# Negated maxima, scores scaled with the mask, and GpSimd's wide instructions issued graph by graph

**Profiler page.** One profiled execution on the slowest core, in us unless ns is written; L12 is line 12 of the kernel. 1 busy time (PEld: TensorE's weight loads), 2 busy tenths in 40 slices (PEclk: granted clock), 3 DMA queues, 4 the chain that ended last, 5 costly groups with the idle time before them and its releaser, 6 DMA issues.

```text
span 2275.9 us, 47439 instructions
## 1 busy us (share of the span) xinstructions
PE 2026.2 (89%) x16984; PEld 1512.2 (66%) x16984; DVE 1887.3 (83%) x3589; ACT 1562.6 (69%) x2994; POOL 845.8 (37%) x632
## 2 busy tenths in 40 slices
PE   5579999999999998999999999999999999999963
PEld 3356667677677676776667677677667777767632
DVE  3677899999989898898889889898889989888543
ACT  2367777777778776777787677778777777787521
POOL 2021344333434442344444243434433344344323
PEclk8799999999999999999999999999999999999986
DMA  3221112122221021222111122221111222111000
GB/s 102 72 54 36 45 31 55 43 57 57 57 57 43 30 56 43 56 56 57 42 37 49 43 56 56 57 56 43 31 47 51 57 57 56 43 40 36 15 10 19
DMA packets 103649, 108.61 MB, mean 48 GB/s; under 512 B 9824, under 2 KB 78432, under 8 KB 103456
## 3 DMA queue, kind: packets, MB, share of 16 engines
q1 hardware_dynamic: 102912, 104.90, 17.3%
q0 software_dynamic: 544, 0.80, 0.2%
HBM read 38.55 MB, written 16.78 MB: 24 GB/s over the span
## 4 chain that ended last, share of the span: by engine, by line
PE 56%; DVE 21%; ACT 13%; issue 7%; POOL 1%; DMA 0%; SPq 0%; DVEq 0%; POOLq 0%; ACTq 0%
PE ps L245 13%; PE ps L247 13%; PE ps L246 13%; PE ps L824 5%; PE ps L1122 5%; PE ps L1048 3%; DVE hid_l L252 3%; DVE nmax L685 3%; ACT area L490 3%; DVE xh L587 2%; PE ps L1102 2%; DVE rot_l L720 2%; DVE qk L666 2%; DVE st L574 1%; ACT L490 1%
## 5 line engine op out<-in xcount | busy, mean ns | idle before, releaser
L252 POOL TENSOR_TENSOR hid_l<-area,hid_h 128x512 f16<-128x512 f32 x128 | 148.7, 1162 | 748.7 <-ACT hid_h L513 748.7
L490 ACT ACTIVATE area<-area,nbias 128x128 f32<-128x128 f32 x1024 | 313.5, 392 | 1.0 <-DVE nbias L687 0.2
L245 PE MATMUL ps<-w_h,hid_h 128*128 128x256 f16 x1024 | 279.0, 272 | 2.7 <-DVE hid_l L252 1.6
L247 PE MATMUL ps<-w_h,hid_l 128*128 128x256 f16 x1024 | 279.1, 273 | 0.0
L246 PE MATMUL ps<-w_l,hid_h 128*128 128x256 f16 x1024 | 279.1, 273 | 0.0
L510 ACT ACTIVATE area<-ps,b_col 128x512 f32<-128x512 f32 x256 | 176.1, 688 | 83.5 <-PE ps L247 82.4
L680 DVE TENSOR_TENSOR area<-ps,biasA 128x1024 f32<-128x1024 f32 x128 | 155.6, 1216 | 66.1 <-PE ps L1041 66.0
L245 PE MATMUL ps<-rot_h,w_h 128*128 128x512 f16 x512 | 195.0, 381 | 12.7 <-DVE rot_l L720 11.2
L246 PE MATMUL ps<-rot_l,w_h 128*128 128x512 f16 x512 | 194.7, 380 | 0.0
L247 PE MATMUL ps<-rot_h,w_l 128*128 128x512 f16 x512 | 194.7, 380 | 0.0
L404 POOL TENSOR_TENSOR ve<-mv,eps_cols 128x4 f32<-128x4 f32 x128 | 26.7, 209 | 418.4 <-DVE mv L579 417.5
(11 more groups left out here) (180 smaller groups left out, 6330.8 us busy)
## 6 DMA issues: line engine op xcount, KB each, us to landing
qkS<-qk SPq DMA_DIRECT2D x384, 128.0 KB, 2.3
xin<-in_x SPq DMA_DIRECT2D x32, 512.0 KB, 3.8
adj_in<-in_adj SPq DMA_DIRECT2D x64, 256.0 KB, 3.8
out<-x SPq DMA_DIRECT2D x32, 512.0 KB, 3.0
area<-in_L_gnn_w SPq DMA_DIRECT2D x2, 1024.0 KB, 11.6
area<-in_L_gnn_Wc SPq DMA_DIRECT2D x2, 256.0 KB, 11.6
area<-in_L_gnn_wq SPq DMA_DIRECT2D x1, 256.0 KB, 3.5
area<-in_L_gnn_wk SPq DMA_DIRECT2D x1, 256.0 KB, 4.3
```

What stands on the lines that cost most here:

```text
L245: pe.matmul(dst, lh, rh, start=start, stop=False, **kw)
L247: return pe.matmul(dst, ll, rh, start=False, stop=stop, **kw)
L252: eng.tensor_tensor(hid_l[:, c % RING, :], hidden[:, c % 2, :], hid_h[:, c % RING, :], ALU.subtract).then_inc(done, 1)
L490: last = act.activation(sc[:, b % 2, h], sc[:, b % 2, h], ACT.Exp, bias=nbias[:, b, h:h + 1], scale=1.0 / QK_SCALE)
```

**Starting point.**

| | before |
|---|---|
| median of 3 runs | 2272.46 us (2272.21 to 2272.55) |
| profiled execution | 2277.72 us |
| span in the profile | 2275.9 us |
| TensorE matmul busy | 2026.2 us (89%) |
| VectorE busy | 1887.3 us (83%), 3589 instructions |
| ScalarE busy | 1562.6 us (69%) |
| GpSimd busy | 845.8 us (37%), 632 instructions |
| mean granted TensorE clock | 0.97 |
| chain that ended last | PE 56%, DVE 21%, ACT 13%, issue 7% |

**Computes.**

```python
# block 0: 8 heads of 32, hidden width 1024
q, k, v = heads(N(x) @ wq + bq), heads(N(x) @ wk + bk), heads(N(x) @ wv + bv)
bias = where(adj > 0, 0.1 * adj * adj, -inf)
attn = softmax(q @ k.T / sqrt(32) + bias)
x1 = x + (attn @ v) @ wo + bo
x2 = x1 + gelu(N(x1) @ w1 + b1) @ w2 + b2
# layers 0 and 1
for l in range(2):
    s = where(adj == 0, -1e10, (x @ Wq[l].T + bq[l]) @ (x @ Wk[l].T + bk[l]).T / sqrt(128))
    attn = where(adj == 0, 0, softmax(s))
    x = N(x + (attn @ x) @ Wc[l].T)
```

**Change tried.** Three things change in the instructions. The two reductions to a maximum write their result with the sign turned, so that the instruction behind each that negated it goes. The scores are scaled by 1 / QK_SCALE in the instruction that adds the mask, and the factor of 1024 on the probabilities, once part of the bias, is applied by ScalarE's copy and VectorE's subtraction behind the transposes. GpSimd's additions and products on 1024 columns become four instructions of 256 columns, one for each graph. TensorE's waits for a free PSUM bank are rewritten: in the loop each list gives one wait, on its first entry, where there were up to four.

```diff
-P_SCALE = math.log(1024.0)
+P_SCALE = 1024.0
...
-            def over_graphs(row):
-                return row.unsqueeze(1).broadcast_to([P, B, D])
+            def by_graph(dst, src, row, op, signal):
+
+                for b in range(B):
+                    last = pool.tensor_tensor(dst[:, b], src[:, b], row, op)
+                last.then_inc(signal, 1)
...
-                pool.tensor_tensor(dst, src, over_graphs(cg_row[:, l, :]), ALU.mult).then_inc(p_cg[l], 1)
+                by_graph(dst, src, cg_row[:, l, :], ALU.mult, p_cg[l])
                 need(pool, p_cg[l], g, 1, 1)
-                pool.tensor_tensor(dst, dst, over_graphs(cb_row[:, l, :]), ALU.add).then_inc(p_c[l], 1)
+                by_graph(dst, dst, cb_row[:, l, :], ALU.add, p_c[l])
...
-                        pool.tensor_tensor(cW, cW, over_graphs(cwb_row[:, :]), ALU.add)\
-                            .then_inc(p_cW, 1)
+                        by_graph(cW, cW, cwb_row[:, :], ALU.add, p_cW)
...
-                        pool.tensor_tensor(x1, x1, over_graphs(b2_row[:, :]), ALU.add).then_inc(p_x1b, 1)
+                        by_graph(x1, x1, b2_row[:, :], ALU.add, p_x1b)
...
-                        pool.tensor_tensor(xin[:, g[1]], xin[:, g[1]], over_graphs(bo_row[:, :]),
-                                           ALU.add).then_inc(p_xb, 1)
+                        by_graph(xin[:, g[1]], xin[:, g[1]], bo_row[:, :], ALU.add, p_xb)
...
-                        need(act, d_nb, g, B, b + 1)
+                        need(act, d_max, g, B, b + 1)
                         for h in range(H):
                             last = act.activation(sc[:, b % 2, h], sc[:, b % 2, h], ACT.Exp,
-                                                  bias=nbias[:, b, h:h + 1], scale=1.0 / QK_SCALE)
+                                                  bias=nmax[:, b, h:h + 1])
...
-                        act.copy(pT16[:, b % 2, 0], psA_heads).then_inc(a_PT, 1)
+                        act.activation(pT16[:, b % 2, 0], psA_heads, ACT.Copy, scale=P_SCALE).then_inc(a_PT, 1)
...
-                        dve.scalar_tensor_tensor(adj_f, adj_in[:, :, :], 0.1 * QK_SCALE, adj_in[:, :, :],
+                        dve.scalar_tensor_tensor(adj_f, adj_in[:, :, :], 0.1, adj_in[:, :, :],
...
-                        dve.tensor_tensor(sc[:, b % 2], psA_heads,
-                                          biasA[:, b].unsqueeze(1).broadcast_to([P, H, P]),
-                                          ALU.add).then_inc(d_S, 1)
+                        dve.scalar_tensor_tensor(sc[:, b % 2], psA_heads, 1.0 / QK_SCALE,
+                                                 biasA[:, b].unsqueeze(1).broadcast_to([P, H, P]),
+                                                 ALU.mult, ALU.add).then_inc(d_S, 1)
...
-                        dve.tensor_reduce(nmax[:, b, :], sc[:, b % 2], AX.X, ALU.max).then_inc(d_max, 1)
-                        need(dve, d_max, g, B, b + 1)
-                        dve.tensor_scalar(nbias[:, b, :], nmax[:, b, :], -1.0 / QK_SCALE, P_SCALE,
-                                          ALU.mult, ALU.add).then_inc(d_nb, 1)
+                        dve.tensor_reduce(nmax[:, b, :], sc[:, b % 2], AX.X, ALU.max, negate=True).then_inc(d_max, 1)
...
-                        dve.tensor_tensor(pT16[:, b % 2, 1], psA_heads, pT16[:, b % 2, 0], ALU.subtract)\
-                           .then_inc(d_PT, 1)
+                        dve.scalar_tensor_tensor(pT16[:, b % 2, 1], psA_heads, P_SCALE, pT16[:, b % 2, 0],
+                                                 ALU.mult, ALU.subtract).then_inc(d_PT, 1)
...
-                            dve.tensor_reduce(cneg[:, l], cs[:, l], AX.X, ALU.max).then_inc(d_cmax[l], 1)
-                            need(dve, d_cmax[l], g, 1, 1)
-                            dve.tensor_scalar(cmax[:, l], cneg[:, l], -1.0, None, ALU.mult).then_inc(d_cnb[l], 1)
+                            dve.tensor_reduce(cmax[:, l], cs[:, l], AX.X, ALU.max, negate=True).then_inc(d_cmax[l], 1)
...
+            def freed(g, *before):
+
+                pair, odd = g
+                for signal, behind, per, k in before:
+                    if not isinstance(pair, int):
+                        pe.wait_ge(signal, pair * (2 * per) + ((odd - behind) * per + k))
+                        return
+                    group = 2 * pair + odd - behind
+                    if 0 <= group < NG:
+                        pe.wait_ge(signal, group * per + k)
+                        return
...
                     elif step == "C0.q":
-                        need(pe, d_cT[0], g, 1, 1)
-                        if isinstance(it, int):
-                            need(pe, d_xT, g, 1, 4)
-                            need(pe, d_cy[1], g, 1, -1)
+                        freed(g, (d_cT[0], 0, 1, 1))
```

More of the change, by code:

```diff
@@ L153, in graph_blocks @@
         nmax = sb("nmax", [P, B, H])
-        nbias = sb("nbias", [P, B, H])
         rec = sb("rec", [P, B, H])
@@ L159, in graph_blocks @@
         cmax, csum, crec, cscale = (sb(n, [P, L, B]) for n in ("cmax", "csum", "crec", "cscale"))
-        cneg = sb("cneg", [P, L, B])
         ps = ctx.enter_context(nc.psum_tensor("ps", [P, 8, 512], F32))
@@ L209, in graph_blocks @@
         d_mt, d_mA, d_mC = sem("d_mt"), sem("d_mA"), sem("d_mC")
-        d_S, d_max, d_nb = sem("d_S"), sem("d_max"), sem("d_nb")
+        d_S, d_max = sem("d_S"), sem("d_max")
         d_PT, d_rec, d_o, d_oT, d_x1 = (sem("d_" + n) for n in ("PT", "rec", "o", "oT", "x1"))
         d_mT, d_lo, d_x2 = (sem("d_" + n) for n in ("mT", "lo", "x2"))
-        d_cT, d_cS, d_cmax, d_cnb = (each_layer("d_" + n) for n in ("cT", "cS", "cmax", "cnb"))
+        d_cT, d_cS, d_cmax = (each_layer("d_" + n) for n in ("cT", "cS", "cmax"))
         d_crec, d_csc, d_cy = (each_layer("d_" + n) for n in ("crec", "csc", "cy"))
@@ L528, in iteration @@
                         elif what == "ex":
-                            need(act, d_cnb[l], g, 1, 1)
+                            need(act, d_cmax[l], g, 1, 1)
                             for b in range(B):
@@ L849, in iteration @@
                     if step == "Q.k0":
-                        need(pe, d_v[0], g, 1, 0)
-                        if isinstance(it, int):
-                            need(pe, d_o, g, B, -4)
+                        freed(g, (d_v[0], 1, 1, 1))
                     elif step == "A.S2":
-                        need(pe, d_PT, g, B, 1)
+                        freed(g, (d_PT, 0, 4, 1))
                     elif step == "M.up4":
-                        need(pe, a_gelu, g, FC, 4)
-                        if isinstance(it, int):
-                            need(pe, d_v[1], g, 1, 2)
+                        freed(g, (a_gelu, 0, 8, 4))
@@ L859, in iteration @@
                     elif step == "C0.q":
-                        need(pe, d_cT[0], g, 1, 1)
-                        if isinstance(it, int):
-                            need(pe, d_xT, g, 1, 4)
-                            need(pe, d_cy[1], g, 1, -1)
+                        freed(g, (d_cT[0], 0, 1, 1))
                     elif step == "A.PT1":
-                        need(pe, d_S, g, B, 3)
+                        freed(g, (d_S, 0, 4, 3))
                     elif step == "M.up5":
-                        need(pe, a_gelu, g, FC, 5)
@@ L868, in iteration @@
-                        if isinstance(it, int):
-                            need(pe, d_v[1], g, 1, 2)
+                        freed(g, (a_gelu, 0, 8, 5))
                     elif step == "C0.k":
[L871 to L874, removed]
+                        freed(g, (d_cT[0], 0, 1, 1))
                     elif step == "Q.q0":
-                        need(pe, d_qk[2], g, 1, 1)
@@ L877, in iteration @@
-                        if isinstance(it, int):
-                            need(pe, d_o, g, B, -4)
+                        freed(g, (d_qk[2], 0, 1, 1))
                     elif step == "M.up6":
-                        need(pe, a_gelu, g, FC, 6)
-                        if isinstance(it, int):
-                            need(pe, d_v[1], g, 1, 2)
+                        freed(g, (a_gelu, 0, 8, 6))
                     elif step == "C0.S":
-                        need(pe, a_cq[0], g, 1, 1)
@@ L885, in iteration @@
-                        if isinstance(it, int):
-                            need(pe, d_xT, g, 1, 4)
-                            need(pe, d_cy[1], g, 1, -1)
+                        freed(g, (a_cq[0], 0, 1, 1))
                     elif step == "A.S3":
-                        need(pe, d_PT, g, B, 2)
+                        freed(g, (d_PT, 0, 4, 2))
                     elif step == "C0.xW":
-                        need(pe, d_cS[0], g, 1, 1)
-                        need(pe, a_ck[0], g, 1, 1)
@@ L893, in iteration @@
-                        if isinstance(it, int):
-                            need(pe, d_xT, g, 1, 4)
-                            need(pe, d_cy[1], g, 1, -1)
+                        freed(g, (d_cS[0], 0, 1, 1))
```

(128 more changed lines are left out.)

**Forecast.** TensorE was taken to set the pace, running dry behind VectorE once per group of four graphs. The sum was 2272 - 37 (hid_l) - 8 (deleted instructions) = 2227 us, with a range of 2190 to 2258 us.

**After the run.** Change in run time: -3.0%.

The changed kernel takes 2207.23 us (median, 2200.41 to 2209.51) against 2272.51 us before in the same comparison: a ratio of 0.9702 with a 95% interval of 0.9686 to 0.9719, or 65 us less.

What follows compares the result with a forecast made beforehand.

Steps and rivals of the forecast that it cites:

- VectorE waits for the running GpSimd instruction to end: VectorE's SBUF-only instructions wait for GpSimd's running 1024-column instruction, 2.40 us long; a four-column one averages 939 ns.
- Quarters would hold VectorE up by at most 0.6 us, and hid_l would fall from 2.46 to about 1.3 us: VectorE beside GpSimd's quarters of about 0.60 us: hid_l, ahead of the q and k split, saves 1.15 us per group.
- 37 us from hid_l, and only 8 us of path time from the two deleted instructions' 105 us: VectorE: hid_l saves 1.15 us in each of 32 groups; deleting L746 and L687 is mostly beside the path.
- hid_l term: VectorE's hid_l subtraction ahead of the split: 37 us saved over 32 groups, within the 51.5 us TensorE waited.
- Nothing for TensorE's rewritten waits: TensorE's waits dropped by the change were priced at nothing.
- Nothing for the scales: Scaling scores with the mask and probabilities in ScalarE's copy leaves the columns read unchanged, so priced at nothing.
- The feared other side: GpSimd's close-following pieces give VectorE no opening, each waits for VectorE: 2291 us; chance of slower by over 0.2%: 0.07.
- the slower end: GpSimd's addition to cW, needed by TensorE's C1.PV, grows 0.6 us in each of 32 groups; kernel ends at 2291 us.

**Why the prediction was right in its mechanism and short in its size.**

The main cause of the gain: VectorE stood through GpSimd's 1024-column instructions of 2.35 us, just ahead of its split of q and k into high and low parts, for which TensorE waits. In the group of four graphs near 1117 us it lost 3.9 us so: 2.26 - 0.17 us in the negation of four maxima and 2.46 - 0.68 us in hid_l, the subtraction that makes the hidden layer's low part. Over all groups these two kinds lost 49 us (64 times 939 - 169 ns) and 51 us (128 times 1076 - 677 ns) beyond their shortest times. The change deleted the first and brought the second down to 12 us (128 times 770 - 677 ns). TensorE's wait on that split fell from 51.5 to 3.4 us, and cutting GpSimd's instructions into quarters, with nothing else changed, took 2.65% off the time, where the whole change took 3.0%.

**VectorE waits for the running GpSimd instruction to end** was the mechanism that the forecast read from a four-column instruction that averaged 939 ns. It held. That instruction's shortest run is 169 ns and its longest 2264 ns; one that began at 1111.14 us ended at 1113.40 us, when GpSimd's instruction ended at 1113.38 us. Put in another form that does not wait, a reduction, it took 157 ns and the kernel 1.5% less time, though nothing was deleted. So the reading that all of VectorE's instructions with operands in SBUF alone wait was too wide: it depends on the form.

**Quarters would hold VectorE up by at most 0.6 us, and hid_l would fall from 2.46 to about 1.3 us.** For hid_l this held: the longest afterwards is 1242 ns against 677 ns without a wait, so at most 0.57 us. It did not hold for every VectorE instruction, as GpSimd has others that stayed whole: the instruction that makes the layers' mask took up to 1400 ns against 414 ns at the shortest, a wait of 0.99 us, beside GpSimd's own subtraction for the hidden layer, 1.16 us long. The estimate of a quarter was off too: it takes 0.73 us and not 0.60 us, and four take 2.79 us for 2.40 us. GpSimd's 105.5 us of extra busy time fell into time that it had idle.

**37 us from hid_l, and only 8 us of path time from the two deleted instructions' 105 us: this step failed by its sizes.** The forecast took hid_l for the late instruction and the deletions for work beside the path. But the deleted four-column negation stands in the same queue ahead of the same split and waited up to 2.1 us there. Quarters cut that wait too, to at most 0.49 us, and with nothing else changed they are worth about 60 us and not 37. Taking out the negation's 64 copies and nothing else made the kernel 2.4% faster, about 54 us and not 8. Nor were the two terms gains to be added: quarters alone are worth about 60 us, negated maxima with their scales alone about 60 us, and the whole change 65 us. Each of the two frees the split of most of its delay (TensorE's 51.5 us of waiting there fall to 3.4 us with quarters and to 11.6 us with negated maxima), and that time can be given back only once. What the deletions add to the quarters, 65 against 60 us with intervals that overlap, is near the 8 us counted, but that is luck: it is small because the quarters had already taken the deleted instruction's wait away, and not because the instruction stood beside the path. The forecast set 51.5 us as the bound of its hid_l term; 48.1 us of it came, against 45 us for the whole forecast.

**The remaining 17 of the 65 us** were in no term. The profiled spans differ by 70.9 us, 6 us more than the medians: 48.1 us on the split, 7.0 us on smaller waits of TensorE, and 15.8 us less busy time. Most of the last goes with the clock. In the kernel before, TensorE waited 2.16 us for the split at 1118 us, and the granted clock was 0.62 in the 4.5 us behind that, so part of it ran at the lower of its two levels, 1.2 GHz and not 2.4 GHz. The view by windows of the kernel before (us; then busy us and instructions of PE, PEld, DVE, ACT and POOL; granted clock; DMA share; GB/s):

```profile
1108.00:1120.00 12.00, 10.03 (x122) 8.14 (x121) 11.83 (x13) 11.00 (x30) 10.01 (x5) 1.00 0.21 66
1120.00:1124.50 4.50, 4.10 (x17) 2.88 (x18) 2.77 (x5) 1.27 (x2) 0.00 (x0) 0.62 0.02 4
```

Of the 172 stretches of 10 us from 240 to 1960 us, five had a granted clock of 0.92 or less before, and none had after. Over the whole execution TensorE was busy for 87 us at the lower level before and for 67 us after; half of the difference, 10 us, is what full speed saves there (an estimate from these two figures). What the other 6 us of busy time are was not found. That a wait on the split makes the clock fall is not shown: there were 31 such waits and only five such stretches, and with TensorE's rewritten waits alone the 31 waits were still there (44.7 us) and only two stretches were left.

**Nothing for TensorE's rewritten waits** held within the change: left out of it, the time was the same. Done alone on the kernel before, it gave 0.65%; a shorter wait on the split (51.5 to 44.7 us) and less busy time at the lower clock (69 us for 87, worth some 9 us by the same estimate) make up most of that, and why the clock stayed up stays open.

**Nothing for the scales** held: the addition of the mask took 1216 ns before and 1217 ns after, the subtraction behind the transposes 1214 ns in both, and ScalarE's copy 1006 and 1020 ns.

**The feared other side**, quarters that give VectorE no opening and GpSimd waiting in turn, came true in its second half only. VectorE gets in after one quarter, and then a quarter waits for it (four in 3.23 us where others took 2.78 us). TensorE's wait for GpSimd's addition to cW grew from 5.6 to 6.8 us in all, not by the 19 us that the slower end assumed.

**What to carry to other kernels.**

When the mean of a tiny VectorE instruction is several times that of another like it, look at its shortest and longest run, and lay its end beside the ends of GpSimd's instructions: if they agree, its cost is the rest of a GpSimd instruction that was running, and cutting that instruction up, changing the small one's form or dropping it all cure the same delay. Such cures give back the same wait of the engine that sets the pace, so their gains are not added: here about 60 us each alone and 65 us together. Nor is that wait a strict bound, as it was 51.5 us here. Moving the wait away from one place is not the same as ending it: where the negation was only put in a form that does not wait and GpSimd's instructions stayed long, the wait came back further down the queue, and 12 of TensorE's 31 waits stayed.

**What the runs showed of the hardware.**

Which VectorE instructions wait for GpSimd depends on their form. The four-column multiplication by a constant took 169 to 2264 ns, the hid_l subtraction with both inputs in SBUF 677 to 2861 ns, but the same four columns through a reduction 156 to 159 ns, and the split of q and k, which has one tensor input in PSUM and one in SBUF, 736 to 754 ns, all with GpSimd's whole instructions beside them. The Trainium skill, "SBUF — State Buffer", section "Who interferes with whom", has VectorE and GpSimd share one port pair that whoever comes first holds for its whole instruction, against VectorE instructions with two SBUF inputs or in a two-port mode such as `tensor_scalar` can enter; it has reductions on this chip free of it, and so instructions with at most one SBUF input outside those modes. The trace agrees on all four forms.

In the kernel after, VectorE got its turn between GpSimd's instructions even where these follow each other at once: the hid_l subtraction began at 1084.01 us, 0.08 us into four quarters, and was done at 1085.20 us, while they ran until 1087.16 us.

Splitting has a price on GpSimd: four instructions of 256 columns took 2.79 us of its busy time where one of 1024 took 2.40 us, so about 0.1 us for each.
